# Drawn-up order and places: main order on three engines and the places of side steps redrawn in a four-layer attention kernel

**Profile.** One profiled execution on the slowest core, in us unless ns is written; L12 is line 12 of the kernel. 1 busy time (PEld: TensorE's weight loads), 2 busy tenths in 40 slices (PEclk: granted clock), 3 DMA queues, 4 the chain that ended last, 5 costly groups with the idle time before them and its releaser, 6 DMA issues.

```text
span 1901.7 us, 37157 instructions
## 1 busy us (share of the span) xinstructions
PE 1762.6 (93%) x14103; PEld 1169.7 (62%) x14156; DVE 1321.3 (69%) x3606; ACT 1108.5 (58%) x3865; POOL 235.3 (12%) x264
## 2 busy tenths in 40 slices
PE   8887999999998999999999999899999999988889
PEld 4555576656666576656666576656766576566456
DVE  5564778677786778777786768867796778766520
ACT  5462846658373855759464765748465774735233
POOL 1002012010111012020111002120120101111100
PEclk9999999999999999999999999999999999999999
DMA  6100000000000000000000000000000000000001
GB/s 191 29 1 19 1 1 2 1 19 2 1 1 7 14 1 1 2 19 2 1 1 1 19 2 1 1 19 2 1 2 1 7 2 1 2 1 1 1 13 35
DMA packets 25718, 20.21 MB, mean 11 GB/s; under 512 B 2307, under 2 KB 23110, under 8 KB 25542
## 3 DMA queue, kind: packets, MB, share of 16 engines
q1 hardware_dynamic: 25320, 17.75, 3.3%
q10 hardware_dynamic: 222, 0.09, 0.0%
HBM read 15.73 MB, written 2.10 MB: 9 GB/s over the span
## 4 chain that ended last, share of the span: by engine, by line
PE 66%; DVE 18%; ACT 10%; issue 4%; POOL 1%; DMA 0%; ACTq 0%; POOLq 0%; DVEq 0%
PE ps L912 18%; PE ps L920 12%; PE ps L1005 5%; PE ps L981 4%; PE ps L991 4%; PE ps L1097 4%; ACT probs L1592 4%; PE ps L1121 4%; PE ps L908 3%; DVE stats L1848 3%; DVE tok L1861 2%; PE ps L1072 2%; ACT s_probs L1592 2%; POOL rstd L744 1%; PE ps L1562 1%
## 5 line engine op out<-in xcount | busy, mean ns | idle before, releaser
L1592 ACT ACTIVATE probs<-ps,neg_max 128x128 f32<-128x128 f32 x1024 | 366.7, 402 | 72.4 <-DVE neg_max L1841 72.1
L1592 ACT ACTIVATION_READ_ACCUMULATOR probs<-ps,neg_max 128x1 f32 x1024 | 247.9, 242 | 0.0
L1592 ACT ACTIVATE s_probs<-ps,s_max 128x128 f32<-128x128 f32 x672 | 185.2, 394 | 73.0 <-DVE s_max L1841 72.8
L744 POOL TENSOR_TENSOR rstd<-var_eps,minus_half 128x4 f32<-128x4 f32 x88 | 91.0, 1034 | 980.8 <-DVE var_eps L1854 980.8
L1586 ACT ACTIVATE probsT<-ps 128x512 f32<-128x512 f32 (+1 forms) x270 | 163.3, 629 | 53.0 <-PE ps L991 49.3
L1841 DVE TENSOR_REDUCE neg_max<-ps 128x4 f32<-128x512 f32 x256 | 168.1, 683 | 33.2 <-PE ps L981 33.1
L1885 DVE TENSOR_TENSOR probs<-probs,inv 128x512 f32<-128x512 f32 x256 | 183.6, 717 | 8.8
L991 PE MATMUL ps<-ident,probs 128*128 128x128 f32 x1024 | 156.4, 280 | 10.4 <-DVE probs L1885 4.9
L1848 DVE BATCH_NORM_STATS2 stats<-ps 128x6 f32<-128x128 f32 x352 | 78.2, 284 | 116.4 <-PE ps L920 113.6
L981 PEld LDWEIGHTS ps<-keys,queries 64*128 64x128 f32 x2048 | 131.1, 189 | 28.7 <-issue 27.1
L991 PEld LDWEIGHTS ps<-ident,probs 128*128 128x128 f32 x1024 | 113.0, 141 | 55.1 <-issue 19.7
(11 more groups left out here) (309 smaller groups left out, 3430.3 us busy)
## 6 DMA issues: line engine op xcount, KB each, us to landing
x_in<-in_x SPq DMA_DIRECT2D x8, 256.0 KB, 3.1
c_in<-in_ctx SPq DMA_DIRECT2D x8, 256.0 KB, 3.9
skip_in<-in_mask_BxS_ik SPq DMA_DIRECT2D x8, 256.0 KB, 3.5
out<-headsT SPq DMA_DIRECT2D x28, 64.0 KB, 1.8
w_qkv_sa<-in_L_xattn_sa_wv SPq DMA_DIRECT2D x2, 256.0 KB, 5.4
bv_all_sa<-in_L_xattn_sa_bv SPq DMA_DIRECT2D x2, 256.0 KB, 6.3
w_qkv_ca<-in_L_xattn_ca_wq SPq DMA_DIRECT2D x1, 512.0 KB, 3.5
w_qkv_ca<-in_L_xattn_ca_wk SPq DMA_DIRECT2D x1, 512.0 KB, 4.4
```

The source lines that it names most:

```text
L1592: last = A(dst[:, u % dst.shape[1], h * 128:h * 128 + 128], bank(st, (tag, "s", u))[:, h * 128:h * 128 + 128], ACT.Exp, bias=src_max[:, u ...
```

**Starting point.**

| what | value |
|---|---|
| timed runs | median 1904.92 us (1901.51 to 1912.71) |
| profiled execution | 1903.43 us, span 1901.7 us, mean granted clock 0.993 |
| PE busy | 1762.6 us (93%) |
| PEld busy | 1169.7 us (62%) |
| DVE busy | 1321.3 us (69%) |
| ACT busy | 1108.5 us (58%) |
| POOL busy | 235.3 us (12%) |
| chain that ended last | PE 66%, DVE 18%, ACT 10%, issue 4%, POOL 1% |
| 40 slices | PE 8 or 9 tenths in each but one; the clock is 9 tenths or more in all |

**Computes.**

```
x = L0(x, ctx)   # self attention, ln1; cross attention, ln2; ffn, ln3
x = L1(x, ctx)   # 16 heads of 8, relu projections, row mask, softmax
x = L2(x, ctx)   # linear attention: encoder layer on ctx, decoder layer on x
x = L3(x, ctx, ...)  # 8 heads of 16, then step: s = silu(s @ A.T) + u_t over 128 tokens
# attention of layer 0
q, k, v = x_q @ wq + bq, x_k @ wk + bk, x_k @ wv + bv
attn = softmax(where(mask, q @ k.T, -inf) / sqrt(64))
out  = (attn @ v) @ wo + bo ;  x = layer_norm(out + residual)
```

**Patch.** The change replaces the tables and nothing else. In `ORDER`, main steps of PE, ACT and DVE stand in another order: PE's pass begins `as0 i1 ak1 aq1` in place of `as0 aq1 i1 ak1`, the next group's `ak0+` comes ahead of `aq0+`, the pairs of late turns mostly run in rising order, and between `y1` and `cq0` PE has three projections in place of four. `ON_VECTOR` holds the same set of steps in another order. `SIDE_AT` and `SETUP_AT` give other places for the same number of side and setup steps. The tables were drawn with the small score products taken at their traced length. The number, shape and engine of the instructions do not change; since banks 2 and 4 alternate in PE's order, some steps come into the other one of them.

```diff
 
 ORDER = {
-    "PE": ("as0 aq1 i1 ak1 av10 ak2 as1 at0 av00 av11 av01 aq2 at1 av02 av03 at2 as2 at3 ak3 ao0 av12 ak4 aq3 "
-            "aq4 as3 ak5 ao1 at5 at4 as4 at6 av13 ak6 ao2 aq5 at8 at7 as5 ak7 aq6 aq7 ao3 at9 as6 ao4 cv00 at11 "
-            "at10 as7 at13 at12 ao5 at14 ao6 at15 ck0 ao7 y1 cv01 cv10 ck1 n1 cv11 cq0 cv02 cs0 cv03 cq1 cq2 cs1 "
-            "cv12 ck2 cq3 ck3 ct1 ct0 cs2 ct2 cv13 ct3 co0 ck4 cs3 ct4 cq4 co1 ct5 cq5 cs4 ck5 ck6 cq6 ct7 co2 "
-            "ct6 cs5 cq7 ct8 co3 ct9 cs6 ck7 ct10 co4 ct11 cs7 ct12 co5 ct13 ct14 co6 ct15 co7 y2 n2 f0 f1 f3 f2 "
-            "y3 i0+ aq0+ ak0+ n3").split(),
-    "ACT": ("aq1 i1 ae0 ae1 ak2 at0 ae2 aq2 at1 ae3 at2 at3 ae4 ae5 ak4 aq3 ao0 aq4 ae6 ae7 at5 at4 at6 ae8 ak6 "
-            "ae9 aq5 at8 ao2 at7 ae10 aq6 ae11 aq7 at9 ae12 ae13 at11 at10 ao4 ae14 at13 ae15 at12 at14 ao6 at15 "
-            "ck0 cq0 ce0 ce1 cq1 cq2 ce2 ck2 cq3 ce3 ct1 ct0 ct2 ce4 ce5 co0 ct3 ck4 ct4 ce6 cq4 ce7 cq5 ct5 ce8 "
-            "ck6 cq6 ce9 ct7 ct6 co2 cq7 ce10 ct8 ce11 ct9 ce12 ce13 co4 ct10 ct11 ct12 ce14 ce15 ct13 ct14 co6 "
-            "ct15 f0 f2 i0+ aq0+ ak0+").split(),
-    "DVE": ("am0 am1 ak1 av10 ax0 ax1 am2 av00 av11 av01 am3 ax2 av02 av03 ax3 am4 am5 ak3 av12 ax4 ax5 am6 am7 "
...
-            "ak5 ao1 ax6 am8 ax7 am9 av13 ax8 ax9 am10 ak7 am11 ax10 ao3 am12 am13 ax11 cv00 ax12 ax13 am14 am15 "
-            "ax14 ao5 ax15 ao7 y1 cv01 cv10 r1 ck1 n1 cm0 cv02 cm1 cv03 cx0 cv11 cm2 cm3 cv12 cx1 ck3 cx2 cx3 cm4 "
-            "cm5 cv13 cx4 cx5 cm6 cm7 co1 cx6 cx7 cm8 cm9 ck5 cx8 cm10 cm11 cx9 cx10 co3 cx11 cm12 cm13 ck7 cx12 "
-            "cx13 cm14 cm15 co5 cx14 cx15 co7 mk+ y2 r2 n2 f1 f3 y3 r3 n3").split(),
+    "PE": ("as0 i1 ak1 aq1 av10 ak2 at0 as1 av00 av11 av01 aq2 av02 av03 at1 as2 at2 aq3 ak3 at3 ao0 av12 ak4 "
+            "as3 ak5 aq4 ao1 at4 at5 as4 at6 av13 ak6 ao2 aq5 at7 at8 as5 ao3 aq6 ak7 aq7 at9 as6 cv00 at10 ao4 "
+            "at11 as7 at12 at13 ao5 at14 ao6 at15 ck0 ao7 y1 ck1 cv10 cv01 n1 cq0 cv02 cs0 cv03 cq1 cv12 cq2 cs1 "
+            "ck2 ck3 ct1 cv11 ct0 cq3 cs2 ct2 cv13 ck4 co0 ct3 cs3 ct4 cq4 co1 cq5 ct5 cs4 ck6 ck5 cq6 ct7 co2 "
+            "ct8 ct6 cs5 cq7 co3 ct9 cs6 ck7 co4 ct11 ct10 cs7 ct13 ct12 co5 ct14 co6 ct15 co7 y2 n2 f0 f1 f3 f2 "
...
+            "y3 i0+ ak0+ aq0+ n3").split(),
+    "ACT": ("i1 ae0 aq1 ae1 ak2 at0 ae2 aq2 ae3 at1 at2 aq3 ae4 at3 ae5 ak4 ao0 ae6 aq4 ae7 at5 at4 at6 ae8 ae9 "
+            "ak6 aq5 at7 at8 ao2 ae10 aq6 ae11 aq7 at9 ae12 ae13 at11 ao4 at10 ae14 at12 ae15 at13 at14 ao6 at15 "
+            "ck0 cq0 ce0 cq1 ce1 cq2 ck2 ce2 ct1 ce3 cq3 ct0 ct2 ce4 ce5 co0 ck4 ct3 ct4 ce6 cq4 ce7 ct5 cq5 ck6 "
+            "ce8 cq6 ct7 ce9 co2 ct8 ct6 ce10 cq7 ce11 ct9 ce12 ce13 ct11 ct10 co4 ct13 ce14 ce15 ct12 ct14 co6 "
+            "ct15 f0 f2 i0+ ak0+ aq0+").split(),
+    "DVE": ("am0 am1 ak1 ax0 av10 ax1 am2 av00 av11 av01 am3 av02 ax2 av03 am4 ax3 ak3 am5 ax4 av12 am6 am7 ax5 "
+            "ak5 ax6 ax7 am8 ao1 am9 av13 ax8 ax9 am10 am11 ak7 ao3 ax10 am12 am13 ax11 cv00 ax12 ax13 am14 am15 "
+            "ax14 ao5 ax15 ao7 y1 ck1 r1 cv01 n1 cv10 cv02 cm0 cm1 cv03 cv12 cx0 cx1 cm2 ck3 cm3 cx2 cx3 cv11 cm4 "
...
 SIDE_AT = {
-    "PE": (3, 6, 8, 13, 15, 15, 17, 17, 19, 19, 22, 22, 22, 23, 23, 25, 26, 27, 27, 30, 31, 31, 33, 33, 35, 36,
...
+    "PE": (4, 8, 11, 13, 15, 15, 18, 18, 19, 19, 21, 22, 22, 23, 23, 24, 25, 26, 26, 30, 31, 32, 33, 33, 35,
...
-SETUP_AT = {"PE": (2, 19, 33, 48, 58, 76, 94, 110, 115),
-            "ACT": (3, 14, 26, 40, 48, 61, 77, 93, 95),
-            "DVE": (2, 18, 29, 43, 54, 72, 82, 96, 100),
+SETUP_AT = {"PE": (1, 19, 34, 49, 58, 77, 96, 112, 115),
+            "ACT": (4, 15, 28, 41, 48, 62, 79, 95, 95),
+            "DVE": (3, 17, 31, 45, 55, 73, 82, 98, 100),
...
```

More of the change, by code:

```diff
@@ L51 @@
 ORDER = {
[5 rows of a table removed]
-            "y3 i0+ aq0+ ak0+ n3").split(),
[4 rows of a table removed]
-            "ct15 f0 f2 i0+ aq0+ ak0+").split(),
[4 rows of a table removed]
-            "cx13 cm14 cm15 co5 cx14 cx15 co7 mk+ y2 r2 n2 f1 f3 y3 r3 n3").split(),
[5 rows of a table added]
+            "y3 i0+ ak0+ aq0+ n3").split(),
[4 rows of a table added]
+            "ct15 f0 f2 i0+ ak0+ aq0+").split(),
[4 rows of a table added]
+            "cx13 cm14 cm15 cx14 co5 cx15 co7 mk+ y2 r2 n2 f1 f3 y3 r3 n3").split(),
     "POOL": ("y1 n1 y2 n2 y3 i0+").split(),
@@ L101 @@
 ON_VECTOR = set(
-    ("ak1 av10 av00 av11 av01 av02 av03 ak3 av12 ak5 ao1 av13 ak7 ao3 cv00 ao5 ao7 cv01 cv10 ck1 cv11 cv02 cv03 "
-     "cv12 ck3 cv13 co1 ck5 co3 ck7 co5 co7 f1 f3")
+    ("ak1 av10 av00 av11 av01 av02 av03 ak3 av12 ak5 ao1 av13 ao3 ak7 cv00 ao5 ao7 ck1 cv10 cv01 cv02 cv03 cv12 "
+     "ck3 cv11 cv13 co1 ck5 co3 ck7 co5 co7 f1 f3")
 .split())
@@ L120 @@
 SIDE_AT = {
[4 rows of a table removed]
-    "ACT": (3, 4, 6, 7, 10, 10, 11, 13, 13, 13, 13, 16, 16, 18, 20, 20, 21, 23, 26, 26, 28, 31, 31, 31, 32, 35,
-            35, 36, 39, 43, 43, 43, 48, 48, 48, 50, 50, 50, 53, 57, 57, 57, 62, 69, 69, 82, 83, 85, 85, 88, 92,
[4 rows of a table added]
+    "ACT": (4, 6, 7, 8, 10, 10, 11, 13, 13, 13, 14, 16, 16, 16, 20, 20, 22, 23, 26, 26, 29, 31, 31, 32, 32, 34,
+            34, 36, 37, 43, 43, 43, 47, 48, 48, 51, 51, 51, 53, 59, 59, 59, 63, 69, 69, 82, 82, 86, 86, 87, 92,
             92, 93, 93, 95, 95, 95, 95, 95, 95, 95, 95, 95, 96, 98),
-    "DVE": (2, 2, 5, 7, 12, 13, 13, 15, 17, 17, 19, 19, 19, 19, 23, 24, 24, 29, 30, 30, 31, 31, 33, 33, 35, 36,
[3 rows of a table removed]
+    "DVE": (3, 4, 7, 9, 12, 13, 14, 16, 16, 16, 19, 19, 20, 20, 22, 23, 24, 28, 30, 31, 31, 32, 33, 34, 34, 36,
[3 rows of a table added]
             106, 107),
-    "POOL": (0, 0, 0, 1, 1, 1, 1, 1, 1, 1, 2, 2, 4),
+    "POOL": (0, 0, 0, 1, 1, 1, 1, 1, 1, 2, 2, 2, 4),
 }
```

**Estimate beforehand.** TensorE's stream was taken to bound the kernel, with only its idle time able to move: 0.5 us less a group, 3.5 us over seven, nothing from start and tail, so 1904.9 - 3.5 = 1901.4 us, range 1888 to 1914 us.

**After the run.** Change in run time: +0.75%.

The changed kernel takes 1918.78 us (median of 7 runs, 1915.14 to 1923.24) against 1902.86 us of before (7 runs, 1900.09 to 1912.71). The ratio, taken over the single runs, is 1.0075, 95% interval 1.0057 to 1.0092: slower, by 15.9 us between the medians and by 15.9 us between the spans of the two profiled executions, 1917.6 and 1901.7 us.

The account below looks back on a forecast made before the run.

Parts of the forecast that it names:

- the sum: Whole kernel: 1904.9 us less 3.5 us of TensorE idle time over seven groups gives 1901.4 us.
- TensorE's stream bounds the kernel, and only its idle time can move: Seven groups with a side: busy time nearly all stays; idle time, about 83 us, is the most any order could win.
- TensorE idles 0.5 us less in a group, 3.5 us over seven: Groups with a side: small score products counted at true length let some waits close, 0.5 us a group.
- The gain from the new places: Steps beside the small score products move by a step or so; 0.5 us less idle a group, 3.5 us over seven.
- The waits of the layer norm turns on DVE's normalising: Side layer norms, two middle stretches: 5.5 us, following from chains through DVE and POOL; places shift one or two steps only.
- The rival: PE step ahead of its bank or operand: 1.4 us in seven groups, 9.8 us, 1915 us; slower by over 0.5%: 0.24.
- the example named: In PE's order: cq0 with one projection fewer behind n1 stands ahead of what its bank or operand allows.
- Nothing from the start and the tail: Outside the seven groups with a side: no time won at the kernel's start or tail.

**Why the prediction was wrong.**

The prediction was 1901.4 us, within 0.5% of before, in a range of 1888 to 1914 us. The kernel took 1918.78 us, 0.75% slower (interval 0.57% to 0.92%). The step that failed is the forecast that TensorE would idle 0.5 us less in each group. A group at full clock took 1.5 us more, 218.45 against 216.94 us, because DVE instructions that the sum had taken at their old length became longer.

**Main cause.** The new order of DVE's steps runs the first scaling of the probabilities of each group, two tensor-tensor products with both inputs in SBUF, while POOL runs two tensor-tensor products of 512 elements per partition. DVE's two took 1.26 and 1.72 us instead of 0.16 and 0.69 us, 2.1 us more. DVE copies the values projection out of its PSUM bank behind them, and TensorE's next step, the turning of the probabilities, refills that bank: it waited 1.7 us, once in each of seven groups. With the scaling moved ahead of one side step, where POOL is idle, and all else as changed, a group fell from 218.45 to 216.62 us and the kernel took 1903.94 us; with POOL's two products cut to 4 columns, in the changed order of every engine, a group fell to 216.63 us and the kernel took 1901.37 us. That second run leaves no room for a cause in the order alone. The loss that the collision makes is 1.8 us a group, 12.8 us over seven.

The Trainium skill ("SBUF — State Buffer", "Who interferes with whom") says that a DVE instruction with two SBUF inputs contends with a GpSimd instruction that reads SBUF, and calls the port pair that they share an exclusive lock. The trace agrees that the two contend: DVE's 4-element product ends with POOL's, at 1288.28 and 1288.27 us. It does not show a full block each time. In the kernel before, a DVE product of 512 elements started 0.07 us behind a POOL scaling of 1.57 us, took 1.16 in place of 0.69 us and ended 0.34 us ahead of it; here the measurement decides. The same section says that a DVE instruction with at most one SBUF input, outside the modes with two ports, does not contend. The trace agrees here too, since a DVE product of a PSUM and an SBUF input kept its 0.69 us beside POOL's first product in the kernel before.

**Point by point.**

- TensorE's stream bounds the kernel, and only its idle time can move: right. The number of matmuls and their shapes are the same, and the loss is idle time of TensorE plus the clock.
- **TensorE idles 0.5 us less in a group, 3.5 us over seven: this is the step that failed.** A group took 1.5 us more. The sum weighed the places of the steps alone and so took every duration as fixed, which was never written down; DVE's busy time rose by 12.7 us at the same 3606 instructions. The trace of the kernel before could have warned of it: of its 256 scalings of 512 elements, 14 took 1.16 in place of 0.69 us, each beside a POOL instruction. The gain from the new places was right in direction and too large: with the collision taken away the redraw gives 216.62 against 216.93 us, 0.3 us a group, 2 us over seven. The waits of the layer norm turns on DVE's normalising, which the prediction held to be bound by the chain through DVE and POOL, did fall, from 5.5 to 1.6 us over two groups; most of it came back as many waits of 0.2 to 0.5 us.
- The rival, that a step of TensorE stands ahead of what its bank allows, and one new wait of 1.4 us in seven groups gives 1915 us: this was the side on which the time ended. The bank and nearly the size were right, 1.7 us, but the example named was another step, the reason of the wait (slower DVE instructions) was not in it, and it was given too small a chance, 0.24. The wait exists only with POOL's collision and only because the turn now stands ahead of the second score product: with those two steps swapped back, and DVE still slow, a group took 216.89 us and the kernel 1906.65 us.
- Nothing from the start and the tail: wrong in two parts that nearly cancel. Up to the first copy to `scan_in` the kernel after took 4.3 us more (399.96 against 395.67 us), of which 1.8 us are the first of the seven collisions. With the collision gone 2.5 us remain; the mean granted clock of this stretch was then 0.97 against 0.99 in the kernel before, and how much of the 2.5 us that makes was not tried. The last stretch was 3.8 us shorter (199.0 against 202.8 us), at a mean clock of 0.99 against 0.96.
- **The clock** was left out. Two of the groups had 6.8 us at the lower level (1.2 GHz), each right behind the 1.7 us wait, and each took 3.15 us more than a group at full clock, 6.3 us together. In the four profiles without that wait (before, the two runs with the collision taken away, and the one with the two steps swapped back, where the wait was 0.19 us) no group between 180 and 1690 us had any. The kernel before with a collision put in had one fall there, of 3.4 us, right behind a wait of 1.76 us. That fits a wait that lets the clock fall, but these are few events, and it is not shown. The executions scatter with the clock: at a mean of 0.990 the changed kernel took 1917.1 to 1919.3 us and the kernel before, in the runs beside the experiments, 1908.2 to 1911.3 us. At equal clock some 8 to 9 us of the difference are left. Counted from the groups it would be seven times 1.5 us, 10.6 us; the executions of one kernel at this clock differ among themselves by 2 to 3 us.

The span's 15.9 us are, in the two profiles: 4.3 us in the first stretch (the first collision included), 9.1 us from six groups at 1.5 us, 6.3 us from two falls of the clock, less 3.8 us in the last stretch.

**What to carry to other kernels.**

When only the order changes, list which instructions of DVE and POOL will now run at the same time. Here a DVE product with both inputs in SBUF cost up to 1.1 us more beside a POOL product of 1.27 us, even with four elements per partition; one that reads PSUM cost nothing more. The trace of the kernel before can show such a price ahead of time: the longest scaling there took 1.157 us and the median one 0.691 us, in one group of equal instructions. Then ask whether the bounding engine still has work in front of the first step that needs the result: here one score product in front of the turn hid all but 0.19 us of the 1.7 us wait. Compare kernels by an event that comes once per round, not by equal windows: at full clock five groups of the kernel before repeat to within 0.02 us, and a 1.5 us loss stands out.

**What the runs showed of the hardware.**

A DVE product of 4 elements per partition, with both inputs in SBUF, took 1.26 us instead of 0.16 us when it started 0.03 us behind POOL's tensor-tensor product of 512 elements, and 0.60 us when it started 0.68 us behind. Each time it ended within 0.03 us of POOL's. The 512-element product that followed started 0.10 us behind POOL's second one, took 1.72 us, 1.03 us more than alone, and ended 0.55 us after it; so it was in all seven groups of each of the three kernels with the collision. Beside a POOL scaling of 1.57 us the same product took 1.16 us, 0.47 us more, and ended 0.34 us before it. POOL's own products did not get longer: 1.26 to 1.28 us in every kernel that has them whole. A fall of TensorE's clock to 1.2 GHz for 6.8 us lengthened a group by 3.15 us.
